# Graph convolution kernel: each row of edges gathered once, node normalisation in three passes, pivots from one whole load

## The edit

Three parts. **Rows gathered once:** the convolutions gather the 1,563 rows themselves, in 392 sets of four, straight from the table of indices, instead of once per tile. TensorE reads for each step of four tiles, from a small table (`feed`), up to which set the rows must be there and in which of the 32 places each tile's row lies. The SyncE queue passes on when sets have landed and when they are free again (`freed` says after which step). `lay_out` builds both tables, and loads the source rows by plain DMA, so that only destinations are gathered there. **Normalisation:** `batch_norm` scales Z by dinv, adds one row vector (the bias falls out against the mean), squares two windows at a time with a four-deep buffer, and then, group by group, scales, adds x (to which beta was added before), takes bn_stats, and lets ScalarE normalise and TensorE compute heads and attention sums (24 columns instead of 16) while the next group is worked on. **Pivots:** the whole destination list is loaded as 125 x 1600, and every 64th element is read from it in SBUF.

```diff
 # find_degrees
-                with nc.allow_non_contiguous_dma(reason="one edge of each row"):
-                    sp.dma_start(piv[0:PIV_P, :], bass.AP(tensor=dst.tensor, offset=0,
-                                                          ap=[[PIV_F * HALF_ROW, PIV_P], [HALF_ROW, PIV_F]])).then_inc(s_piv, 16)
+                sp.dma_start(all_i[0:PIV_P, :], dst.rearrange("(p n) -> p n", n=each)).then_inc(s_piv, 16)
...
-                load_edges(act, all_i, dst, E_GNN, s_ld)
...
+        piv = all_i[:, 0:each:HALF_ROW]
 # lay_out
+                sp.dma_start(got_src[:, 0:whole_blocks, :],
+                             src_rows[0:whole_blocks * P, :].rearrange("(b q) n -> q b n", q=P)).then_inc(s_src, 16)
...
-                    for n, rows in enumerate((src_rows, dst_rows)):
-                        nc.gpsimd.indirect_dma_start(
-                            out=got[:, n, b, :], out_offset=None, in_=rows,
-                            in_offset=bass.IndirectOffsetOnAxis(ap=row_i[:, b:b + 1], axis=0)).then_inc(s_got, 16)
+                    nc.gpsimd.indirect_dma_start(
+                        out=got_dst[:, b, :], out_offset=None, in_=dst_rows,
+                        in_offset=bass.IndirectOffsetOnAxis(ap=row_i[:, b:b + 1], axis=0)).then_inc(s_got, 16)
...
+                for q in range(ntb // chunk):
+                    at = slice(q * chunk, (q + 1) * chunk)
+                    dve.wait_ge(s_rowd, q + 1)
+                    me.did(v.tensor_scalar(win_row[0:1, at], ps[0:1, 3, 0:chunk], float(NW - 1), None, ALU.min))
+                    me.link(v.tensor_tensor(row_of[:, :], ps[0:1, 2, 0:chunk], step_f[0:1, at], ALU.add))
+                    dve.sem_inc(s_win)
+                    me.link(v.tensor_scalar(row_n[:, at], row_of[:, :], float(rows_of - 1), None, ALU.min))
...
 # both convolutions
+def issue_gathers(nc, pool, table, idx, got, s_got, s_free):
+    for g in range(sets_bound(E_GNN)):
+        if g >= SLOTS:
+            pool.wait_ge(s_free, g - SLOTS + 1)
+        for j in range(QT):
+            nc.gpsimd.indirect_dma_start(
+                out=got[:, g % SLOTS * QT + j, :], out_offset=None, in_=table,
+                in_offset=bass.IndirectOffsetOnAxis(ap=idx[:, g * QT + j:g * QT + j + 1], axis=0)).then_inc(s_got[g % SLOTS], 16)
+
+def pass_on(nc, sp, freed, s_got, s_rows, s_mm, s_free):
+    def step(g, i, s, first, last):
+        done = None
+        if past(g, 2):
+            done = sp.value_load(freed[0:1, bass.ds(g - 2, 1)], min_val=1, max_val=tiles_bound(E_GNN) // QT)
+        sp.wait_ge(s_got[s], i * (16 * QT) + 16 * QT)
+        sp.sem_inc(s_rows)
+        if done is not None:
+            sp.wait_ge(s_mm, done)
+            sp.sem_inc(s_free)
+    rounds(sp, sets_bound(E_GNN) // SLOTS, step)
+
+def row_slots(nc, feed, k):
+    at = k * (1 + QT)
+    needed = nc.tensor.value_load(feed[0:1, bass.ds(at, 1)], min_val=1, max_val=sets_bound(E_GNN))
+    slots = nc.values_load_multi_w_load_instructions(
+        feed[0:1, bass.ds(at + 1, QT)], engines=[mybir.EngineType.PE], min_val=0, max_val=SLOTS * QT - 1,
+        skip_runtime_bounds_check_because="the row's number is masked to a slot")[1]
+    return needed, slots
...
                 def product(k, i, s, first, last):
+                    needed, slots = row_slots(nc, feed, k)
                     pe.wait_ge(s_hot, k + 1)
-                    pe.wait_ge(s_got[s], i * (16 * QT) + 16 * QT)
+                    pe.wait_ge(s_rows, needed)
...
-                        m = nc.tensor.matmul(part[:, s % 2, j, :], hot[:, s % 4, j, :], got[:, s, j, :],
+                        m = nc.tensor.matmul(part[:, s % 2, j, :], hot[:, s % 4, j, :], got[:, bass.ds(slots[j], 1), :],
 # batch_norm, VectorE (new lines alone)
+                for g in range(groups):
+                    v.tensor_tensor(group(Z, g), group(Z, g), group(dinv, g)[:, :, None].to_broadcast([P, GW, D]),
+                                    ALU.mult).then_inc(s_y, 1)
...
+                for g in range(groups):
+                    m = v.tensor_tensor(group(Z, g), group(Z, g), spread(shift), ALU.add)
...
+                for g in range(groups):
+                    if g >= XG:
+                        with_beta(g)
+                    me.link(v.tensor_tensor(group(Z, g), group(Z, g), spread(scale), ALU.mult))
+                    v.tensor_tensor(group(Z, g), group(Z, g), xg[:, g % XG, :, :], ALU.add).then_inc(s_x2, 1)
+                    if g:
+                        take_scales(g - 1)
+                    take_stats(g)
+                take_scales(groups - 1)
 # batch_norm, ScalarE
+                for k in range(pairs_of):
+                    g = k // per
+                    if k % per == 0:
+                        take_root(nc, act, group(rstd, g), group(root, g), s_ask, s_root, g + 2)
+                        act.wait_ge(s_n, g + 1)
+                        act.wait_ge(s_st2[g], 16)
+                    normalise(k)
+                    if k >= 1:
+                        copy_turned(k - 1)
+                    if k >= 2:
+                        copy_heads(k - 2)
```

More of the change, by code:

```diff
@@ L318, in load_edges @@
     return 32 if rest else 16
[L321 to L336, removed]
 SR = E_FFN // P
@@ L588, in find_degrees @@
     flat = cols * P
+    each = PIV_F * HALF_ROW
     assert PIVOTS * HALF_ROW == E_GNN and PIV_P * PIV_F == PIVOTS
@@ L772, in lay_out @@
         zero_r = sb("zero_r", [P, NW])
-        ends = sb("ends", [P, 1])
+        turn_w = sb("turn_w", [P, NW])
+        down = sb("down", [P, 4])
+        row_of = sb("row_of", [1, chunk])
+        passed_n = sb("passed_n", [1, sets], I32)
         own_i = sb("own_i", [P, blocks], I32)
@@ L784, in lay_out @@
         after = sb("after", [P, ntb])
-        got = sb("got", [P, 2, blocks, P], I32)
+        row_n = step_i[0:1, :]
+        passed = sb("passed", [P, sets])
+        got_src = sb("got_src", [P, blocks, P], I32)
+        got_dst = sb("got_dst", [P, blocks, P], I32)
         back_f = sb("back_f", [P, 2, 2, P])
@@ L859, in _ @@
                 dve.wait_ge(s_endc, 1)
-                me.link(v.tensor_copy(ends[0:NW, :], small[0:NW, 1:2]))
-                v.tensor_scalar(after[0:NW, :], step_f[0:NW, :], ends[0:NW, 0:1], None, ALU.is_ge).then_inc(s_row, 1)
+                me.link(v.tensor_copy(down[0:NW, :], small[0:NW, 0:4]))
+                v.tensor_scalar(after[0:NW, :], step_f[0:NW, :], down[0:NW, 0:1], None, ALU.is_ge).then_inc(s_row, 1)
+                me.link(v.tensor_scalar(passed[0:NW, :], step_f[0:NW, 0:sets], float(QT), float(QT), ALU.mult, ALU.add))
+                me.link(v.tensor_scalar(passed[0:NW, :], passed[0:NW, :], down[0:NW, 2:3], 0.0, ALU.subtract, ALU.max))
+                v.tensor_scalar(passed[0:NW, :], passed[0:NW, :], down[0:NW, 3:4], None, ALU.min).then_inc(s_passed, 1)
                 me.did(v.tensor_scalar(both[:, 0, :], deg[:, :], 1.0, None, ALU.add))
@@ L884, in _ @@
                 pe.wait_ge(s_ends, 1)
-                nc.tensor.matmul(small[0:NW, 1:2], ends_r[0:1, :], c["ones"][0:1, 0:1], start=True, stop=True).then_inc(s_endc, 1)
-                window_row(nc, c, None, pe, ps, ntb, after, s_row, s_rowd, s_win, win_row)
+                for m, row in enumerate((ends_r, turn_w, first_r, rows_r)):
+                    turn = nc.tensor.matmul(small[0:NW, m:m + 1], row[0:1, :], c["ones"][0:1, 0:1], start=True, stop=True)
+                turn.then_inc(s_endc, 1)
+                pe.wait_ge(s_row, 1)
+                for q in range(ntb // chunk):
+                    at = slice(q * chunk, (q + 1) * chunk)
+                    if q:
+                        pe.wait_ge(s_win, q)
+                    nc.tensor.matmul(ps[:, 3, 0:chunk], c["ones"][0:NW, :], after[0:NW, at], start=True, stop=True)
+                    nc.tensor.matmul(ps[0:1, 2, 0:chunk], down[0:NW, 1:2], after[0:NW, at], start=True,
+                                     stop=True).then_inc(s_rowd, 1)
+                pe.wait_ge(s_passed, 1)
+                nc.tensor.matmul(ps[:, 1, 0:sets], c["ones"][0:NW, :], passed[0:NW, :], start=True, stop=True).then_inc(s_sum, 1)
                 for b in range(blocks):
@@ L943, in _ @@
                 nc.scalar.copy(steps, c["iota_f"][:, :]).then_inc(s_step, 1)
[L945 to L951, removed]
+            @block.sync
+            def _(sp):
+                pass_on(nc, sp, freed, s_got, s_rows, s_mm, s_free)
             @block.gpsimd
             def _(pool):
[L955 to L966, removed]
+                issue_gathers(nc, pool, table, idx, got, s_got, s_free)
             @block.vector
@@ L1042, with convolve_and_sort @@
 BACK_LAG = 7
-def convolve_and_sort(nc, c, ps, table, Z, idx, lo_f, win_row, src, dst, merged, ffn_idx, same, ends, dst_hi, dst_lo):
+def convolve_and_sort(nc, c, ps, table, Z, idx, lo_f, win_row, feed, freed, src, dst, merged, ffn_idx, same, ends, dst_hi, dst_lo):
     head, head_row, dst0, whole = ends
@@ L1066, in convolve_and_sort @@
```

(130 more changed lines are left out.)

310 lines of the change are left out of this document (139 added, 171 removed).

## The computation

```python
loop = arange(12500); src, dst = concat([src, loop]), concat([dst, loop])
deg = segment_sum(ones, dst); dinv = rsqrt(deg); norm = dinv[src] * dinv[dst]
def gcn_conv(x, W, b): return segment_sum((x @ W)[src] * norm[:, None], dst) + b
def batch_norm(x):     return gamma * (x - mean(x, 0)) * rsqrt(var(x, 0) + 1e-5) + beta
h  = gcn_conv(layernorm(x), W1, b1); h = gcn_conv(h, W2, b2)
x2 = x + batch_norm(h)
xn = layernorm(x2)                                    # per node, no weights
h  = (xn @ W_gat).reshape(N, 4, 4)                    # the heads
a_src, a_dst = (h * att_src).sum(-1), (h * att_dst).sum(-1)
```

## Baseline

| what | value |
|---|---|
| median of 3 runs | 6892.45 us (6889.54 to 6893.43) |
| profiled execution, time / span | 6892.8 us / 6891.1 us |
| PE busy | 4184.5 us (61%) |
| PEld busy | 3244.6 us (47%) |
| DVE busy | 3490.6 us (51%) |
| ACT busy | 606.0 us (9%) |
| POOL busy | 4530.6 us (66%) |
| DMA | 701.92 MB, mean 102 GB/s |

### Its profile

The page is one execution under the profiler, slowest core; times in us unless marked ns, Lnnn a source line. Parts: engine busy times, 40 slices in busy tenths (PEclk is TensorE's granted clock), DMA queues, the critical chain, the costliest instruction groups (busy, mean ns, idle before and its releaser), DMA issues. The chain is left out here.

```text
span 6891.1 us, 60643 instructions
## 1 busy us (share of the span) xinstructions
PE 4184.5 (61%) x15985; PEld 3244.6 (47%) x15985; DVE 3490.6 (51%) x6702; ACT 606.0 (9%) x1648; POOL 4530.6 (66%) x4693
## 2 busy tenths in 40 slices
PE   0255555555655585655555565656079999999800
PEld 0133334343433364444444444444078888888700
DVE  4566555555554465555555555555921222222249
ACT  1000000000000010000000000002212222222200
POOL 5677777777777707777777777770017777777750
PEclk9988787878777787777777877778559999999955
DMA  3333333333333323333333333331522222222256
GB/s 102 116 101 103 103 104 103 104 103 104 104 109 105 105 92 105 105 105 105 105 105 105 105 105 105 105 105 30 190 52 56 63 63 75 66 70 63 67 201 262
DMA packets 372516, 701.92 MB, mean 102 GB/s; under 512 B 99930, under 2 KB 235334, under 8 KB 370950
## 3 DMA queue, kind: packets, MB, share of 16 engines
q0 software_dynamic: 202848, 456.45, 23.4%
q1 hardware_dynamic: 154334, 215.11, 9.4%
q10 hardware_dynamic: 15208, 28.99, 1.1%
HBM read 569.07 MB, written 132.75 MB: 102 GB/s over the span
## 5 line engine op out<-in xcount | busy, mean ns | idle before, releaser
L963 POOL DMA_INDIRECT v_got<-rows,v_ring x1664 | 1572.8, 945 | 660.9 <-issue 494.9
L1112 POOL DMA_INDIRECT u_got<-rows,u_ring x1664 | 1610.4, 968 | 506.7 <-issue 488.1
L1333 PE MATMUL ps<-u_got,u_hot 128*128 128x256 f32 x3328 | 1171.4, 514 | 935.4 <-issue 690.6
L1033 PE MATMUL ps<-v_got,v_hot 128*128 128x256 f32 x3328 | 1175.2, 515 | 849.7 <-DMA v_got<-rows,v_ring 652.0
L1333 PEld LDWEIGHTS ps<-u_got,u_hot 128*128 128x128 f32 x3328 | 819.6, 258 | 1282.5 <-issue 877.9
L1033 PEld LDWEIGHTS ps<-v_got,v_hot 128*128 128x128 f32 x3328 | 807.4, 254 | 1138.5 <-DVE Z L1003 948.9
L1807 POOL DMA_INDIRECT a_got<-rows,ffn_idx x1122 | 1081.0, 963 | 342.0 <-issue 342.0
L1144 DVE TENSOR_TENSOR Z<-Z,ps 128x256 f32 x1664 | 699.1, 420 | 939.0 <-PE ps L1333 757.0
L1003 DVE TENSOR_TENSOR Z<-Z,ps 128x256 f32 x1664 | 699.5, 420 | 856.4 <-PE ps L1033 673.4
L1910 PE MATMUL ps<-a_xt,a_w 128*128 128x256 f32 x3136 | 703.5, 380 | 9.2 <-DMA a_b2r<-in_L_ffn_b 9.2
L1921 PE MATMUL ps<-a_w,a_hid 128*128 128x256 f32 x3136 | 700.8, 379 | 0.0
(11 more groups left out here) (366 smaller groups left out, 2804.9 us busy)
## 6 DMA issues: line engine op xcount, KB each, us to landing
made<-a_y SPq DMA_DIRECT2D x49, 1024.0 KB, 4.6
g_y<-made SPq DMA_DIRECT2D x49, 1024.0 KB, 7.9
u_got<-rows,u_ring POOLq DMA_INDIRECT x1664, 2.7
v_got<-rows,v_ring POOLq DMA_INDIRECT x1664, 2.7
a_got<-rows,ffn_idx POOLq DMA_INDIRECT x1122
places<-a_rows ACTq DMA_DIRECT2D x11, 1224.0 KB, 5.7
rows<-Z SPq DMA_DIRECT2D x7, 1792.0 KB, 12.2
rows<-Z SPq DMA_DIRECT2D x49, 256.0 KB, 2.2
```

The source lines that it names most:

```text
L963: nc.gpsimd.indirect_dma_start(out=got[:, s, j, :], out_offset=None, in_=table, in_offset=bass.IndirectOffsetOnAxis(ap=ring[:, s, j:j + 1] ...
L1033: m = nc.tensor.matmul(part[:, s % 2, j, :], hot[:, s % 4, j, :], got[:, s, j, :], start=True, stop=True)
L1112: nc.gpsimd.indirect_dma_start(out=got[:, s, j, :], out_offset=None, in_=table, in_offset=bass.IndirectOffsetOnAxis(ap=ring[:, s, j:j + 1] ...
L1333: m = nc.tensor.matmul(part[:, k % 2, j, :], hot[:, k % 4, j, :], got[:, s, j, :], start=True, stop=True)
```

## Forecast, written ahead of the run

GpSimd's gathers, issued in a row, were taken to set the convolutions' pace. Convolutions -240 + 10, normalisation -200, pivots -28 and layout +5 summed to -453 us, so 6440 us, range 6385 to 6530.

## On the chip

The kernel now needs 6.8% less time.

The changed kernel takes 6422.43 us (median of 4 runs, 6419.60 to 6423.60) against 6892.94 us: the ratio is 0.9318, with a 95% interval of 0.9301 to 0.9334, so 470 us less. The forecast was 6440 us (6385 to 6530).

What follows compares the result with a forecast made beforehand.

Steps and rivals of the forecast that it cites:

- the 10 us of doubt: Convolutions: 10 us allowed against the saving, for stretches where the sort keeps VectorE nearly as busy as a set allows.
- 240 us less were forecast: Both convolutions: GpSimd's gathers set the pace, so 96 fewer in each, at 1.25 us, take 240 us off.
- The way to end slower: Convolutions: TensorE's loads and two handovers cost 2.1 us per set beside 3.65 us products; about 7335 us; slower given 0.03.
- 200 us less were forecast: Normalisation: merged VectorE passes and heads moved under the last pass cut 452 us to about 250 us, 200 us less.
- 28 us less were forecast: Pivots: a contiguous load arrives near 20 us, so the gathers behind it start 28 us sooner.
- the step that gave the cause: Pivots: the strided load of every 64th destination held VectorE idle until 48.61 us, 40.35 us of it waiting.
- 5 us more were forecast: Layout: more small VectorE work at its end but half its gathers, together 5 us more.

## Afterwards

### Why the prediction was right, and where a step of it was not

The main cause of the 470 us is that each convolution issues 96 fewer gathers, where the time that GpSimd takes to issue its gathers is all that sets how long a convolution lasts: 244.7 us by the traces. Next to it stands the normalisation with 197.7 us. The kernel ended 18 us under the forecast of 6440 us, by the traces 20.5 us: this is the 10 us of doubt, 4.7 us more from the gathers and 6.3 us more from the layout, less 3.9 us that normalisation and pivots fell short, and 3.4 us that no term stood for, between the convolutions and at the end.

**Convolutions: 240 us less were forecast, minus 10 us of doubt; the traces have 125.1 + 119.6 = 244.7 us.** The forecast multiplied 96 gathers by 1.25 us. In the first convolution, where the sort runs on VectorE, one gather costs 1.27 us, before (2115.9 / 1664) as after (1990.8 / 1568); 96 of these are 122 of the 125.1 us saved there. With 96 gathers added to each convolution of the changed kernel, of 256-byte rows that nothing reads, the convolutions grew by 119.9 and 119.2 us, and the kernel by 238 us, to 6672.49 us. So neither the 25 MB that are no longer moved nor the new handover (SyncE passing on when rows have landed and places are free) made the gain. The 10 us for stretches in which the sort might fill VectorE were not needed.

**The way to end slower, TensorE's register loads and the handovers costing 2.1 us per step of four tiles, did not come about.** GpSimd waits for nothing in the changed kernel but 0.3 us of issue per gather. With the five loads before each step done twice the kernel took 6442.84 us, a ratio 0.0014 higher, which is within the intervals; in the trace its convolutions grew by 0.25 to 0.33%, and the attention, whose code is the same, by 0.31%. TensorE's products of a step take 3.26 us at most in the 16 us of the second convolution that were read, out of the 4.7 us that a step has.

**Normalisation: 200 us less were forecast; 197.7 us were measured.** The size was right, in part because two misses cancel, and the mechanism was only half named. The stage before was counted as 452 us, and from VectorE's first instruction in it (4668.8 us) to the attention's first gather (5130.6) it is 461.8; what stays was put at 251 us, and it is 262.6 (4395.2 to 4657.8). The forecast took the last phase as VectorE's: 7 x 18 us and 30 us for the last group and its stores. VectorE does take 17.3 us per group (first and last scaling at 4499.6 and 4603.5 us). But what is left when it is done is more than one group of work: TensorE runs at a granted clock of 0.50, its lower level of 1.2 GHz, is busy for 89.7 of 119 us under the pass, and needs 32.4 us more behind it, against about 17 us for one group's heads (a seventh of the two together).

With the heads taken out from under the last pass the kernel took 6532.01 us, 99 us more, and its normalisation 92.9 us more by the trace. So the overlap is 93 of the 197.7 us. The rest, about 105 us, is read from the traces, and no run takes it apart:

- 19.5 us up to the column sums (68.8 to 49.3 us). 7.5 us of these are no pass at all: before, VectorE waited that long for the load of the small weights ahead of its first pass, and now it scales Z by dinv first and waits for the weights behind that. The forecast had no term for it.
- 20.9 us from there until the column scale is known (76.0 to 55.1 us). VectorE makes one pass in it before and after; what changed is that ScalarE squares two windows at a time with four buffers, where it had one window and two buffers.
- About 66 us in the last phase, from the first scaling to the attention's first gather (317.0 to 158.2 us, 158.8 less, of which 93 are the overlap). VectorE makes fewer passes in it: for each group it had six over 128x3584 elements, and now has two, the statistics (4.67 us) and the addition of beta to x.
- Less 1.5 us that the stage starts later behind the last gather.

The Trainium skill, "TensorE: Matmul & The Clock Gate", Part 4: PE-mode transpose, says that transposes do not count as TensorE activity in the way that lifts its clock. The trace of the kernel before agrees as far as it goes: in the 125 us of its heads TensorE was busy for 117 us, a third of its matmuls were transposes, and the granted clock stayed at 0.50. Whether the transposes or the narrow products of 16 columns kept it there, no run shows.

**Pivots: 28 us less were forecast; 26.4 us were measured, but the step that gave the cause was wrong.** It said that the strided load of every 64th destination held VectorE until 48.61 us. With the strided load put back into the changed kernel the pivots were there at 23.64 us, the first gather started 1.5 us later, and the kernel took 6439.28 us, a ratio 0.0009 higher, within the intervals. What had changed beside it is the load of the whole list: 127 rows of 1,563 elements before, 125 rows of 1,600 now. The 127-row transfer alone, added back, lets the DMA traffic fall to 26 GB/s for some 14 us (24 to 38 us) and holds ScalarE's queue for 24.38 us, while 128 rows of nearly the same length leave the traffic at 337 to 345 GB/s. By itself, though, it delays the first gather by only 5.5 us. Only the kernel before, which has both, shows the 26 us; that they multiply because the small pieces queue behind the long rows on one DMA engine is my reading, and no run shows it. So the number was right by luck of the change's make-up, which removed both loads at once, and not for the reason given.

The Trainium skill, "DMA: Bandwidth & Descriptors", Why a DMA increments its semaphore by 16 and not by 1, says that a DMA uses the largest number of engines up to 16 that divides the outer dimension of both its sides, and names 127 partitions as a case of one engine. The 26 GB/s with 127 rows against 337 to 345 GB/s with 128 agree, and so does the DMA share beside the 26 GB/s, 0.06 to 0.07, about one of 16 engines.

**Layout: 5 us more were forecast; it became 1.3 us shorter up to the first gather of the convolution.** Half of its gathers went (13 instead of 26), and these had been on its path: the last of them starts at 237.7 us instead of 283.9. The new tables' work on VectorE took nearly all of that back: what reads the gathered destinations starts at 258.9 instead of 286.5 us, 27.6 us earlier, of which 26.4 come from the earlier start. The gathers of this stage also show that 0.944 us is not what a gather always costs (durations ns min/median/max, first and last start us):

```profile
L813 POOL DMA_INDIRECT t_got_dst<-dst_rows,t_row_i x13: 944/3488/3501, 206.1 to 237.7; - x13
```

Seven of the 13 take 3.49 to 3.50 us each, one after the other from 214.9 us on, while VectorE scales Z in seven passes over 128x3584 elements (213.7 to 240.4 us); before, seven of the 26 took 3.49 to 4.04 us beside the same passes.

### What to carry to other kernels

Where one engine issues small gathers back to back, count them: in the convolutions here each cost 1.25 to 1.27 us, whether it fetched 256 or 1,024 bytes per row, and a duplicate that only spares bookkeeping costs as much as a needed one. Work of another engine that stands behind a long pass is worth moving under it even where both then take a little longer, but look at the slower engine's clock to see what will be left over. Undo the parts of a change one at a time before putting down a cause: the load that looked slow here cost 1.5 us alone, and its neighbour with 127 rows 5.5 us alone; only the kernel with both was 26 us late.

### What the runs showed of the hardware

With a DMA of 127 rows of 6,252 bytes under way and little else, the traffic was 26 GB/s, and the next DMA of the same queue stayed in the sequencer for 24.38 us; with 128 rows of 6,248 bytes the traffic was 337 to 345 GB/s and the next DMA took 0.61 us. An indirect gather took GpSimd 0.944 to 0.946 us (medians) and 0.30 us of issue, for 256-byte rows as for 1,024-byte rows, but 3.5 us while VectorE ran passes over 128x3584 elements. Five register loads on TensorE before each step, doubled, could not be seen in a step of 4.7 us.
